# Halved 64-column products, a reordered first layer, and latent attention whose exponentials are divided after the context product

## What was changed

Six things are changed together. (1) The products that give 64 columns from a 128-column weight tile (`ft` folds and the first half of `ok`) are issued as two products of 64 weight columns each, one per half of the output rows. (2) In the first layer the operations of VectorE and ScalarE are put in another order, the inverse root is cut into two parts, the own tile's exponentials come ahead of the copy of `ft0`, the rounding has one operation less, and the broadcast of gamma and beta (`gb`) is made of two products over a zeroed tile. (3) The last quarter of `fa0` follows the transpose of `h1`, and `fw3` moves from the latent attention to the wait ahead of it. (4) `keep_warm` products: 4 more ahead of `ht41`, 2 ahead of `ht71`, 12 in place of 10 ahead of `ht81`; those ahead of `bo1`, `ml0`, `qe0` go. (5) The exponentials are no longer divided before the transpose. The reciprocals of the sums are spread over 64 columns by GpSimd, transposed by TensorE (`is0`, `is1`, eight transposes), copied by ScalarE, and multiplied into the context product when VectorE evacuates it. (6) The second half of the queries (`qe1`) is computed in two halves with score products between, VectorE copies six of the eight transposed blocks and ScalarE two, and PSUM banks are assigned by hand in this stage.

```diff
-    WARM_HT = [0, 0, 0, 0, 0, 0, 0, 0, 10]
+    WARM_HT = [0, 0, 0, 0, 4, 0, 0, 2, 12]
     order += D_ORDER
-    order += ["ft3", "ht71", "qe0", "rb", "qe1"]
-
-    E_STEPS = ["sc0", "sc1", "sc2", "sc3", "sc4", "sc5", "fw3", "px0", "px1", "sc6", "sc7", "px2", "px3", "cx0+", "px4", "px5", "px6", "cx0-",
-               "px7", "cx1+", "cx1-", "ex0+", "ex0-"]
-
-    E_DVE = ["sc0", "sc1", "sc2", "sc3", "px0", "px1", "sc4", "sc5", "px2", "px3", "sc6", "sc7", "px4", "px5", "px6", "px7", "cx0-",
-             "cx1-"]
+    order += ["ft3", "ht71", "fw3", "rb"]
+
+    E_STEPS = ["qe0", "qe1+", "sc0", "sc1", "sc2", "sc3", "qe1-", "px0", "sc4", "sc5", "px1", "sc6", "sc7", "px2", "px3", "cx0+",
+               "px4", "is0", "px5", "cx0-", "px6", "cx1", "px7", "is1", "ex0+", "cx2", "ex0-"]
+
+    E_DVE = ["qe0", "sc0", "sc1", "sc2", "sc3", "qe1", "px0", "sc4", "sc5", "px1", "sc6", "sc7", "px2", "is0", "px3", "px4", "is1",
+             "px5", "cx0", "cx1", "cx2"]
+    E_ACT = [f"sc{j}" for j in range(8)] + ["is0", "px6", "px7", "is1"]
     order += [name.strip("+") for name in E_STEPS if not name.endswith("-")]
+    E_BANKS = {f"{kind}{j}": j for kind in ("sc", "px") for j in range(8)}
+    E_BANKS |= {"qe0": 6, "rb": 5, "qe1": 7, "cx0": 0, "is0": 1, "is1": 2, "cx1": 3, "cx2": 5, "ex0": 4}
...
+            sp.wait_ge(s["sim_zeroed"], 1)
...
-                            last = pe.matmul(pb[:, c * HG * DC + j * DC:c * HG * DC + (j + 1) * DC],
-                                             FOLD3[:, h, c * P:(c + 1) * P], FB[:, h % 2, h % 8 // 2, :], start=True, stop=True)
+                            for rows in halves:
+                                last = pe.matmul(pb[rows, c * HG * DC + j * DC:c * HG * DC + (j + 1) * DC],
+                                                 FOLD3[:, h, c * P + rows.start:c * P + rows.stop], FB[:, h % 2, h % 8 // 2, :],
+                                                 start=True, stop=True)
...
+                if n == OWN:
+                    gb = fill("gb")
                 pb = fill(f"ml{n}")
                 pe.matmul(pb[:, 0:w], SQ[:, tile(n)], MZ, start=True, stop=True)
                 if n == OWN:
-                    keep_warm("ml0", 2)
+                    pe.wait_ge(loaded["gb"], 32)
+                    pe.matmul(gb[:, 0:D], ones, spread_rows[:, 0:D], start=True, stop=True)
...
-            fold("fa0")
-
+            fold_queries(0, (0, 1, 2))
             transpose_h(1)
-            keep_warm("bo1", 2)
+            fold_queries(0, (3,))
...
-                        pe.matmul(pb[:, i * M:(i + 1) * M], ATB[:, h, :], EM[:, OWN, h * M:(h + 1) * M], start=(i == 0), stop=False,
-                                  skip_group_check=True)
+                        for rows in halves:
+                            pe.matmul(pb[rows, i * M:(i + 1) * M], ATB[:, h, rows], EM[:, OWN, h * M:(h + 1) * M], start=(i == 0),
+                                      stop=False, skip_group_check=True)
...
-            keep_warm("qe0", 1)
+            fold("fw3")
+            pe.wait_ge(s["root_spread"], 1)
+            pb = fill("rb")
+            full(pe.matmul(pb[:, 0:P], ones, RD, start=True, stop=True), "rb")
             evac("ht71")
-            for j in two:
-                if j:
-                    evac("ft3")
-                pb = fill(f"qe{j}")
-                for i in range(4):
-                    last = chunks(pb[:, tile(i)], lambda c: Tall[:, c, tile(4 * j + i)], lambda c: HT[:, c, own_tokens])
-                full(last, f"qe{j}")
-                if j == 0:
-                    pe.wait_ge(s["root_spread"], 1)
-                    pb = fill("rb")
-                    full(pe.matmul(pb[:, 0:P], ones, RD, start=True, stop=True), "rb")
+            evac("ft3")
...
+                if kind == "qe":
+                    pb = ps[:, banks.bank(name), :] if part == "-" else fill(name)
+                    for i in {"": (0, 1, 2, 3), "+": (0, 1), "-": (2, 3)}[part]:
+                        last = chunks(pb[:, tile(i)], lambda c: Tall[:, c, tile(4 * j + i)], lambda c: HT[:, c, own_tokens])
...
-                    pe.wait_ge(s["px_scaled"], j + 1)
+                    evac(f"sc{j}")
                     pb = fill(name)
                     for k in range(2):
                         for c in range(C):
                             last = pe.transpose(pb[:, tile(2 * k + c)], PX[:, j % PX_BUFS, k, c * P:(c + 1) * P], ident)
+                elif kind == "is":
+
+                    pe.wait_ge(s["shares_spread"], j + 1)
+                    pb = fill(name)
+                    for i in range(4):
+                        last = pe.transpose(pb[:, tile(i)], SPREAD[:, 4 * j + i, :], ident)
...
+            similarity_exp(OWN)
             fold("ft0")
-            similarity_exp(OWN)
             columns_out(0)
+            inverse_root((OWN,), eps_ln)
             fold("fw0")
-            inverse_root((OWN,), eps_ln)
             fold("fw1")
+            ternary_T(OWN)
             fold("fa2")
-            ternary_T(OWN)
...
+                spread = SPREAD[:, 4 * j:4 * j + 4, :].rearrange("p a (x d) -> p (a x) d", x=2)
+                own.mark(pool.tensor_copy(spread, shares), s["shares_spread"], j + 1)
...
+            half_variance((OWN,), EPS_LN)
+            add_rows("ax0", 0)
+            newton((OWN,))
+            scaled_rows(1)
+            statistics((0,), rows)
+            evac_ht(1, OWN)
             evac(dve.tensor_scalar(col[:, 1:2], full("wsum")[:, 0:1], 1.0 / (D * D), 1e-6, ALU.mult, ALU.max), "wsum")
-            add_rows("ax0", 0)
-            normalize(1)
-            evac_ht(1, OWN)
-            statistics((0,), rows)
+            half_variance((0,), EPS_LN)
             weight_scales()
+            newton((0,))
+            scaled_rows(2)
...
-                own.step(dve.tensor_scalar(qs, qs, 127.0, None, ALU.mult))
-                inverse_root((n,), EPS_LN)
-                own.step(dve.scalar_tensor_tensor(out=qs, in0=rstd[:, n:n + 1], scalar=127.0e8, in1=qs, op0=ALU.mult, op1=ALU.min))
-                own.settle()
-                own.step(dve.tensor_scalar(h, h, qs, MAGIC, ALU.mult, ALU.add))
-                own.settle()
-                own.step(dve.tensor_scalar(h, h, -MAGIC, 127.0, ALU.add, ALU.min))
-                own.settle()
-                own.mark(dve.tensor_scalar(XQ[:, n, :], h, -127.0, None, ALU.max), s["xq_ready"], 2 - n)
+                newton((n,))
+                own.step(dve.scalar_tensor_tensor(out=qs, in0=rstd[:, n:n + 1], scalar=1.0e8, in1=qs, op0=ALU.mult, op1=ALU.min))
+                own.settle()
+                own.step(dve.tensor_scalar(h, h, qs, 127.0, ALU.mult, ALU.mult))
+                own.settle()
+                own.step(dve.tensor_scalar(h, h, MAGIC, -MAGIC, ALU.add, ALU.add))
+                own.settle()
+                own.mark(dve.tensor_scalar(XQ[:, n, :], h, 127.0, -127.0, ALU.min, ALU.max), s["xq_ready"], 2 - n)
...
-            normalize(2)
+            half_variance((OWN,), EPS_SIM)
             dve.wait_ge(evacuated[banks.bank("gb")], banks.after("gb"))
-            inverse_root((OWN,), EPS_SIM)
             similarity(OWN)
+            newton((OWN,))
             similarity_scaled(OWN)
...
+            similarity(0)
+            newton((OWN,))
+            scaled_rows(4)
...
-            def scale(j):
-                h0 = head_of(j, 0)
-                total = esum[:, h0:h0 + 3:2]
-                dve.wait_ge(evacuated[banks.bank(f"sc{j}")], banks.after(f"sc{j}"))
-                own.step(dve.reciprocal(total, total))
-                own.settle()
-                for k in range(2):
-                    px = PX[:, j % PX_BUFS, k, :]
-                    ins = dve.tensor_scalar(px, px, esum[:, head_of(j, k):head_of(j, k) + 1], None, ALU.mult)
-                    if k:
-                        own.mark(ins, s["px_scaled"], j + 1)
-                    else:
-                        own.step(ins)
+            def shares_of(j):
+
+                total = esum[:, 8 * j:8 * j + 8]
+                for u in range(4 * j, 4 * j + 4):
+                    dve.wait_ge(evacuated[banks.bank(f"sc{u}")], banks.after(f"sc{u}"))
+                own.mark(dve.reciprocal(total, total), s["shares_ready"], j + 1)
+
+            def context_out(j):
+                pairs = [slice(0, 4), slice(4, 6), slice(6, 8)][j]
+                dve.wait_ge(evacuated[banks.bank(f"is{(j + 1) // 2}")], banks.after(f"is{(j + 1) // 2}"))
+                cols = (pairs.stop - pairs.start) * P
+                evac(dve.tensor_tensor(CT[:, pairs, :].rearrange("p a b -> p (a b)"), full(f"cx{j}")[:, 0:cols],
+                                       SHARES[:, pairs, :].rearrange("p a b -> p (a b)"), ALU.mult), f"cx{j}")
...
+                    evac(dve.tensor_copy(PXT[:, j].rearrange("p h c t -> p (h c t)"), full(name)), name)
+                elif kind == "is":
+                    shares_of(j)
```

(100 more changed lines are left out.)

15 lines of the change are left out of this document (6 added, 9 removed).

## What the kernel has to compute

```python
x = x + linear_attention(layernorm(x))                      # L0 attn
sim = (layernorm(x) @ kv.T @ kv) @ kv.T / 16                # L0 xattn, kv = ctx @ W_k.T + b_k
x = x + softmax(layernorm_eps(sim) * gamma + beta)
x = x + int8_rounded(layernorm(x)) @ ternary(weight).T      # L0 ffn
x = x + slot_attention(layernorm(x))                        # L1 attn, 16 heads, 64 slots
# L1 xattn: latent attention, 16 heads, per head a folded query matrix T[h] (256 x 64) and W2[h] (64 x 256)
scores = einsum('bshq,hqr->bhsr', q_big, W_qr) @ k_r        # = layernorm(x) @ T[h] @ kv_rope.T
attn   = softmax(scores, axis=-1)                           # over 256 context rows
ctx_c  = einsum('bhsl,bld->bhsd', attn, kv_rope)            # 64 columns per head
x = x + einsum('bhsd,hkd->bshk', ctx_c, w_kc_kv).reshape(b, s, H*K) @ Wo.T
x = x + moe(layernorm(x))                                   # 16 routed + 2 shared experts
```

## Where the time went without the edit

| | before |
|---|---|
| time, median of 3 | 172.09 us (171.85 to 191.18) |
| span of the profiled execution, slowest core (4) | 170.6 us |
| fastest core (7) of that execution, and its mean granted clock | 168.3 us, 1.000 |
| mean granted clock of cores 0, 4, 5 (170.5, 170.6, 170.5 us) | 0.990 |
| TensorE matmul busy | 158.8 us (93%) |
| VectorE busy | 99.3 us (58%) |
| ScalarE busy | 61.7 us (36%) |
| chain that ended last: TensorE, VectorE, ScalarE | 77%, 14%, 3% |

### Its profile

How to read it: one execution, slowest core, us unless ns; L and a number is a source line. 1 busy time by engine, 2 the same in 40 slices (tenths; PEclk the granted TensorE clock), 3 DMA queues, 4 the chain that set the end, 5 groups by cost and what they waited for, 6 DMA issues and landing times.

```text
span 170.6 us, 3134 instructions; the slowest of 8 cores (168.3 to 170.6 us)
## 1 busy us (share of the span) xinstructions
PE 158.8 (93%) x1213; PEld 125.2 (73%) x1213; DVE 99.3 (58%) x283; ACT 61.7 (36%) x159; POOL 5.0 (3%) x14
## 2 busy tenths in 40 slices
PE   7799989779999999999999999989888997999992
PEld 7686777664898555796556787879657887999990
DVE  0657768884925518859250358252896336765563
ACT  3242344443151460414625526120699111612210
POOL 0000000000180000000000000000000000000000
PEclk9999999995999999999999999999999999999999
DMA  5999999999989993599000069930000000000000
GB/s 135 258 254 321 351 221 331 390 285 282 340 224 251 413 325 113 165 307 255 13 0 0 4 175 338 294 121 0 0 0 0 4 0 4 0 0 0 4 2 31
DMA packets 5243, 26.50 MB, mean 155 GB/s; under 512 B 984, under 2 KB 1581, under 8 KB 3373
## 3 DMA queue, kind: packets, MB, share of 16 engines
q1 hardware_dynamic: 5229, 26.30, 50.4%
HBM read 26.17 MB, written 0.13 MB: 154 GB/s over the span
## 4 chain that ended last, share of the span: by engine, by line
PE 77%; DVE 14%; ACT 3%; issue 2%; DMA 2%; ACTq 0%; DVEq 0%
PE ps L357 33%; PE ps L690 4%; PE ps L806 3%; DVE arena L1404 3%; PE ps L631 2%; PE ps L778 2%; PE ps L392 2%; PE ps L567 2%; PE ps L660 2%; PE ps L418 2%; PE ps L607 2%; DMA X<-in_x 2%; PE ps L423 2%; PE ps L769 2%; PE ps L376 1%
## 5 line engine op out<-in xcount | busy, mean ns | idle before, releaser
L357 PEld LDWEIGHTS ps<-HT,dw 128*128 128x128 f32 x208 | 24.6, 192 | 0.8 <-issue 0.5
L357 PE MATMUL ps<-HT,dw 128*128 128x128 f32 x208 | 24.9, 276 | 0.0
L357 PE MATMUL ps<-dw,HT 128*128 128x512 f32 x48 | 24.3, 642 | 0.5 <-ACT HT L863 0.5
L357 PEld LDWEIGHTS ps<-dw,HT 128*128 128x128 f32 x48 | 9.0, 202 | 9.5 <-issue 8.6
L366 PE MATMUL ps<-warm 128*128 128x128 f32 x78 | 12.3, 309 | 1.0 <-POOL warm L1064 1.0
L366 PEld LDWEIGHTS ps<-warm 128*128 128x128 f32 x78 | 11.3, 222 | 1.3 <-POOL warm L1064 1.0
L845 ACT ACTIVATE nt<-mv,const 128x1 f32<-128x1 f32 (+1 forms) x11 | 3.2, 293 | 20.6 <-DVE mv L1103 20.6
L1314 DVE TENSOR_TENSOR arena<-ps,const 128x512 f32<-128x512 f32 x8 | 5.2, 686 | 9.2 <-PE ps L644 5.4
L1057 ACT ACTIVATE arena<-ps,fb 128x128 f32<-128x128 f32 x18 | 5.5, 365 | 13.4 <-PE ps L357 13.3
L1034 ACT ACTIVATE arena<-ps,arena 128x256 f32<-128x256 f32 x16 | 7.4, 494 | 6.6 <-DVE arena L1404 6.5
L1476 DVE SCALAR_TENSOR_TENSOR arena<-ps,fb,arena 128x128 f32<-128x128 f32 x18 | 5.4, 345 | 6.0 <-ACT arena L1057 6.0
(11 more groups left out here) (226 smaller groups left out, 274.9 us busy)
## 6 DMA issues: line engine op xcount, KB each, us to landing
arena<-in_fold_out SPq DMA_DIRECT2D x4, 1152.0 KB, 11.8
dw<-in_ffn_in SPq DMA_DIRECT2D x3, 1024.0 KB, 9.2
arena<-in_fold_q SPq DMA_DIRECT2D x2, 1152.0 KB, 11.7
dw<-in_ffn_out SPq DMA_DIRECT2D x1, 2304.0 KB, 14.6
dw<-in_wv SPq DMA_DIRECT2D x4, 512.0 KB, 8.6
dw<-in_wg SPq DMA_DIRECT2D x4, 512.0 KB, 6.5
dw<-in_wo SPq DMA_DIRECT2D x1, 2048.0 KB, 13.7
dw<-in_ffn_in SPq DMA_DIRECT2D x1, 1536.0 KB, 6.8
```

The source lines that it names most:

```text
L357: last = pe.matmul(dst, lhsT(c), rhs(c), start=(c == 0), stop=(c == C - 1))
```

## Measured

Faster: a run takes 2.8% less time than it did.

The changed kernel is faster: ratio to the kernel before 0.9715, 95% interval 0.9668 to 0.9762, measured side by side. With 172.23 us for the kernel before that is 167.3 us, a gain of 4.9 us (0.0285 x 172.23). The prediction said 164.5 us, a gain of 7.6 us. The profiled execution of the changed kernel took 170.67 us: one core of the eight ended at 168.4 us, the others at 163.9 to 165.9 us. So cores are compared that were granted the full clock: core 1 of before with core 0 of after.

What follows compares the result with a forecast made beforehand. TensorE was taken to bound the middle, the serial VectorE and ScalarE chain the first layer. Terms 1.7 + 0.85 + 2.8 + 1.3 + 1.0 = 7.6 us took 172.1 to 164.5 us, range 162.0 to 167.6.

Steps and rivals of the forecast that it cites:

- First layer: Stretch up to the slot attention: reordered VectorE and ScalarE chain, one rounding operation less and split fa0 save 2.8 us.
- the judgement "little": First layer, fold ft0: halving its products was said to give little; no size was given.
- the price of the four idle-time products: Ahead of ht41: four warm products were said to fill the wait; no cost was counted for them.
- Slot attention: Halved products save 53 ns a record: 1.7 us on L607's 32 records, 0.85 us on ft2's 16.
- Clock: Stretch from 38.4 us, granted 0.95 of full speed: warm products filling the wait before it likely return 1.3 us.
- Latent attention: Moving fw3 out, division leaving VectorE and an earlier start by halves, against eight added transposes: 1.0 us saved.

## Looking back

### Why the prediction was right in its direction and too high by half

- **The main cause of the gain is the halving of the 64-column products (each issued as two products of 64 weight columns), and next to it the new order of the first layer.** The changed kernel came to a ratio of 0.9715 at first and later, on another chip, to 0.976. With the halving undone the ratio was 0.989, on a chip where the kernel before took nearly the same time (174.8 beside 174.7 us). So the halving carried about 0.013 of 0.024, 2.3 us of 4.2 us, with intervals of about 0.005 either way. In the old order the halving alone gave 0.0055, 1.0 us; the new order with its idle-time products alone gave 0.0086, 1.5 us. The rest is the latent attention, which no run changed alone, and what the two parts give only together, about 0.85 us in the first layer. Counted from the first transposes of a core, the slot attention starts after 31.4 us in the kernel before, 30.9 us with the halving alone, 30.1 us with the new order and its idle-time products, and 28.7 us with both.
- **First layer: 2.8 us forecast, 2.7 us measured, but not from the parts that were named.** The prediction put all 2.8 us down to the new order and said that the shorter fold ft0 gives little and ft1 nothing, because they fill waits. The new order with the idle-time products brought 1.3 us, and the halves on top of it 1.35 us: 0.6 us through ft0 (from ft0 to tq1, the transpose of the rounded rows, 6.12 us in place of 6.73 us) and 0.76 us through ft1 (from tq1 to the transpose ht41 4.21 us in place of 4.97 us). Two steps failed. For ft0 the judgement "little" failed, which was read from the old trace: there TensorE had 0.96 us to spare ahead of tq1, in the changed kernel 0.15 to 0.3 us. Even in the old order the halves brought 0.5 us. For ft1 the step that failed is the price of the four idle-time products, which the prediction put at nothing: with whole folds they end 1.0 us after VectorE has the rows for ht41 ready (35.10 and 36.13 us), with halves 0.3 us after (34.41 and 34.70 us). The 0.85 us that only both parts together give is of the size of that price, about 0.9 us. Without the idle-time products the new order alone would have brought some 2.2 us; this is an estimate, no run shows it. That the sum of the stretch was right is in part luck.
- **A wait that the prediction didn't see.** The earlier TensorE reaches the fold of heads 8 to 15 before its weights have landed. In the changed kernel's profile three cores waited 0.74, 1.87 and 3.11 us; the last two ended last (165.9 and 168.4 us, the others 163.9 to 164.9). With that fold on weights that had landed no core waited, and the cores ended within 1.5 us of each other. What the wait costs the kernel's time was not resolved (ratios 0.971 without it and 0.976 with it, intervals overlapping). The old order isn't free of it: with the halving alone one core waited 1.95 us, with three idle-time products added to the kernel before one waited 1.88 us.
- **Slot attention: the term was 2.55 us and measured 1.22 us.** A record was priced by busy time divided by count, 119 ns before and 33 ns after. Busy time counts more than the next product has to wait: a group of 16 records was busy for 1.90 us, but what follows it started after 1.73 us, 108 ns a record; 32 halved records take 1.08 us, 34 ns. Three groups give 3 x 0.65 = 1.95 us. The products around them took back 0.5 us: the one ahead of a halved group takes 0.1 us longer from start to start (1.88 and 1.91 us in place of 1.78 and 1.82 us), and those behind ok take 1.09 and 1.00 us in place of 0.94 and 0.95 us, and the group ft2 itself took 1.17 us; why stays open. A new wait took another 0.36 us: VectorE stands still for 0.28 us ahead of the second half of the output gating, and the transposes behind it wait 0.36 us. The fold ft3, halved too, gave 0.1 us net of the two idle-time products put behind it. The Trainium skill, page "TensorEngine Tiling (Array Packing)", section "Theoretical Speedup", gives up to 2 times for a dimension of at most 64; the trace agrees with the bound, with 1.73 to 1.08 us, 1.6 times.
- **Clock: the term was 1.3 us; the cause is shown, the price is not.** Where the clock falls was right: without the idle-time products three of eight cores took 5.40 us for the first eight products of the slot attention in place of 3.70 us and ended about 1 us behind the others, and with four of them none of 40 cores in five profiles did. In the kernel's time it was not found as such: adding three to the kernel before moved it by a ratio of only 0.999 (0.995 to 1.002), and the removal of four from the changed kernel, 0.981 beside 0.976, is within the intervals. In the first measurement the slowest core gained 5.4 us (170.6 to 165.15 us, the mean of two executions) and the median core 4.3 us; the difference of 1.1 us is an estimate of what the slowest cores had from the clock there, from one profiled execution of the kernel before.
- **Latent attention: 1.0 us forecast, 0.71 us measured.** Moving the fold fw3 ahead saved 1.09 us of products and made the stretch ahead of the queries 0.41 us longer. From the queries on, TensorE's idle time fell from 2.6 us of 26.16 to 1.0 us of 25.04; of what is left, 0.56 us waits for the scaling of the second half of the queries and 0.26 us for GpSimd, which spreads the sums. This is what was forecast, as far as the trace shows; no run changed this stage alone.
- **Time outside the span, which had no term.** The kernel's time exceeds the span of its slowest core by 1.74 to 1.92 us in every execution of the kernel before on the two later chips, and by 2.14 to 2.30 us in every execution of the changed kernel and of the three made from it. So about 0.4 us of what the cores gained does not reach the kernel's time. It didn't come with the new first layer alone (1.74 to 1.90 us); its cause stays open.
- The terms that missed are the slot attention by 1.3 us, the latent attention by 0.3 us, the clock by 0.2 us if the estimate holds, and the 0.4 us outside the span. They make up 2.2 us of the 2.7 us between 7.6 and 4.9 us; the rest is not resolved, and the late loads are part of it.

### What to carry to other kernels

An operation that fills a wait today is off the path only as long as the other engine stays late: when a change shortens both sides, work out the new start of each side and take the later one, do not price each part in the old trace. Idle-time products are free only while the wait is longer than they are: here four cost 0.1 us behind halved folds and about 0.9 us behind whole ones. Compare stretches from an event that both kernels have on the same core, as the cores of one execution began up to 1.5 us apart. Price a product that repeats by the distance from the start of a group to the start of what follows, not by busy time over count. And when a stretch starts earlier, look up when the loads land that it reads, on every core and not on the slowest one alone.

### What the runs showed of the hardware beyond that

The two chips of the experiments granted less than full clock for a part of the slot attention, in which TensorE was busy without a break. Changed kernel on the second of them, core 4, by stretch (TensorE's busy time is the second figure, the granted clock the third from the end):

```profile
44.00:52.00 8.00, 8.00 (x86) 7.72 (x85) 3.35 (x10) 2.95 (x7) 4.06 (x7) 0.83 0.85 271
52.00:60.00 8.00, 8.00 (x31) 3.90 (x30) 3.52 (x6) 2.99 (x5) 0.00 (x0) 0.82 1.01 286
60.00:70.00 10.00, 10.00 (x97) 5.48 (x95) 6.49 (x4) 2.91 (x5) 0.00 (x0) 1.00 0.79 263
```

0.82 is neither full speed nor the 0.50 that one core showed behind its wait. The Trainium skill, page "TensorE: Matmul & The Clock Gate", section "Seeing it yourself", names a peak-current limit at 13/16, which is 0.81, for a die of which three cores run dense products, and says that it holds while the load lasts. The level agrees with 0.82 and 0.83; here the clock came back to 1.00 at 60 us with TensorE as busy as before. The kernel before took 174.7 us on that chip and 172.2 us in the first measurement, so absolute times of the two must not be mixed.

The wait of 0.28 us on VectorE stood in every kernel with the new first layer, with and without halved products, at the same operation and on all cores, and in none with the old one. Changed kernel in the first measurement, core 0, timeline of VectorE:

```profile
98.64 0.17 DVE L1410 TENSOR_TENSOR arena<-arena 128x8 f32<-128x8 f32 x1 [0.52 <-ACT arena L1025]
99.08 2.16 DVE L1416 SCALAR_TENSOR_TENSOR arena<-ps,arena 128x128 f32<-128x128 f32 x8 [0.28 <-DVE arena L1410]
```

Nothing in the operation or in what it waits for differs between the kernels; its place in VectorE's program does. What causes it stays open.
